# Chunk sums of the softmax on POOL, projection three tiles ahead, and an expert's weight split moved into the second attention pass

## The diff under test

In the second pass POOL adds the two key chunks of the exponents, one pair of heads at a time, and the product with the ones runs over that sum once. The high part of the quotient moves from DVE to ACT, the low part from POOL to DVE, two groups later. Quarters 2 and 3 of the first expert's weights are loaded ahead of the second pass and split during it in eight pieces of 512 columns (groups 1 to 8 on ACT, 2 to 9 on DVE); quarters 0 and 1 are loaded into the raw buffers during the pass and split between the projection's tiles. The transposes come three tiles behind the projection, the gate four, with four buffers for `x3`.

```diff
@@ SyncE
+            for q in range(2, WQ):
+                sp.wait_ge(wq_lo_ready, DC)
+                load_quarter(0, q)
             for q in range(2):
-                sp.wait_ge(wq_lo_ready, DC)
+                sp.wait_ge(hi_piece, PIECES * (q + 1))
+                sp.wait_ge(lo_piece, PIECES * (q + 1))
                 load_quarter(0, q)
...
-                if i in (1, 2, 6, 7):
-                    n = (1, 2, 6, 7).index(i)
-                    sp.wait_ge(hi_split, n + 1)
-                    sp.wait_ge(lo_split, n + 1)
-                    load_quarter((n + 2) // WQ, (n + 2) % WQ)
+                if i in (4, 5):
+                    sp.wait_ge(hi_split, i - 3)
+                    sp.wait_ge(lo_split, i - 3)
+                    load_quarter(1, i - 4)
@@ POOL
             for n in range(B * NWIN * DC):
-                pool.wait_ge(oT_hi_ready, n + 1)
-                pool.tensor_tensor(out=oT_lo[:, out_slot(n), :], in0=o_f[:, n % 2, :],
-                                   in1=oT_hi[:, out_slot(n), :].bitcast(F32), op=ALU.subtract).then_inc(oT_lo_ready, 1)
+                if n >= 2:
+                    pool.wait_ge(pv_done, n - 1)
+                for pair in range(2):
+                    heads = slice(2 * pair, 2 * pair + 2)
+                    pool.wait_ge(exp_done, 2 * n + pair + 1)
+                    pool.tensor_tensor(out=pair_sum[:, n % 2, heads], in0=probsT[:, n % 2, heads, 0, :],
+                                       in1=probsT[:, n % 2, heads, 1, :], op=ALU.add).then_inc(pair_summed, 1)
@@ ACT
+            def split_hi_piece(p):
+                q, c = 2 + p // PIECES, p % PIECES
+                act.wait_ge(raw_loaded[q % 2], 16)
+                act.activation(w_hi[:, q * QCOLS + c * PIECE:q * QCOLS + (c + 1) * PIECE],
+                               w_raw[:, q % 2, c * PIECE:(c + 1) * PIECE], ACT.Copy).then_inc(hi_piece, 1)
...
+            def keep_oT_hi(n):
+                act.wait_ge(o_ready, n + 1)
+                act.activation(oT_hi[:, out_slot(n), :], o_f[:, n % 2, :], ACT.Copy).then_inc(oT_hi_ready, 1)
+
             for n in range(B * NWIN * DC):
                 exponents(n)
+                if 1 <= n <= 2 * PIECES:
+                    split_hi_piece(n - 1)
+                if n >= 2:
+                    keep_oT_hi(n - 2)
+            for n in range(B * NWIN * DC - 2, B * NWIN * DC):
+                keep_oT_hi(n)
...
-                if i in (0, 1, 4, 6):
-                    split_hi(0, (0, 1, 4, 6).index(i), 0)
+                if i in (1, 2):
+                    split_hi(0, i - 1, 0)
@@ DVE
+            def keep_oT_lo(n):
+                dve.wait_ge(oT_hi_ready, n + 1)
+                dve.tensor_tensor(oT_lo[:, out_slot(n), :], o_f[:, n % 2, :], oT_hi[:, out_slot(n), :].bitcast(F32),
+                                  ALU.subtract).then_inc(oT_lo_ready, 1)
+
+            def split_lo_piece(p):
+                q, c = 2 + p // PIECES, p % PIECES
+                cols = slice(q * QCOLS + c * PIECE, q * QCOLS + (c + 1) * PIECE)
+                dve.wait_ge(hi_piece, p + 1)
+                dve.tensor_tensor(w_lo[:, cols], w_raw[:, q % 2, c * PIECE:(c + 1) * PIECE], w_hi[:, cols].bitcast(F32),
+                                  ALU.subtract).then_inc(lo_piece, 1)
+
             def keep_heads(n):
                 dve.wait_ge(pv_done, n + 1)
                 own.then(dve.reciprocal(sum_inv[:, n % 2, :], banks[n % 2][:, WIN:]))
                 if n >= 2:
+                    keep_oT_lo(n - 2)
                     dve.wait_ge(oT_lo_ready, n - 1)
                 dve.tensor_tensor(o_f[:, n % 2, :], banks[n % 2][:, 0:WIN], sum_inv[:, n % 2, :],
                                   ALU.mult).then_inc(o_ready, 1)
-                dve.wait_ge(o_ready, n + 1)
-                dve.tensor_copy(oT_hi[:, out_slot(n), :], o_f[:, n % 2, :]).then_inc(oT_hi_ready, 1)
 
             for n in range(B * NWIN * DC):
                 keep_heads(n)
+                if 2 <= n <= 2 * PIECES + 1:
+                    split_lo_piece(n - 2)
+            for n in range(B * NWIN * DC - 2, B * NWIN * DC):
+                keep_oT_lo(n)
...
-                if i >= 1:
-                    copy_x3T(i - 1)
-                if i in (1, 2, 5):
-                    split_lo(0, (1, 2, 5).index(i), 0)
-            copy_x3T(NT - 1)
-            split_lo(0, 3, 0)
+                if i >= LAG:
+                    copy_x3T(i - LAG)
+                if i in (3, 4):
+                    split_lo(0, i - 3, 0)
+            for i in range(NT - LAG, NT):
+                copy_x3T(i)
@@ PE
-                for part in range(2):
-                    for a in range(2):
-                        for h in range(4):
-                            col = (4 * g + h) * HD
-                            side = v_sb[:, b * AT + w + a, col:col + HD] if part == 0 else ones_sum[:]
-                            last = pe.matmul(banks[n % 2][h * HD:(h + 1) * HD, part * WIN:(part + 1) * WIN], side,
-                                             probsT[:, n % 2, h, a, :], start=(a == 0), stop=(a == 1))
+                for a in range(2):
+                    for h in range(4):
+                        col = (4 * g + h) * HD
+                        pe.matmul(banks[n % 2][h * HD:(h + 1) * HD, 0:WIN], v_sb[:, b * AT + w + a, col:col + HD],
+                                  probsT[:, n % 2, h, a, :], start=(a == 0), stop=(a == 1))
+                pe.wait_ge(pair_summed, 2 * n + 2)
+                for h in range(4):
+                    last = pe.matmul(banks[n % 2][h * HD:(h + 1) * HD, WIN:], ones_sum[:], pair_sum[:, n % 2, h, :],
+                                     start=True, stop=True)
                 last.then_inc(pv_done, 1)
...
-                if i >= 2:
-                    turn_x3(i - 2)
-                if i >= 3:
-                    gate(i - 3)
+                if i >= LAG:
+                    turn_x3(i - LAG)
+                if i >= LAG + 1:
+                    gate(i - LAG - 1)
```

More of the change, by code:

```diff
@@ L63 @@
 TC = SLOT_TILES + 1
+X3_SLOTS = 4
+LAG = 3
 WQ = 4
@@ L66 @@
 QCOLS = WCOLS // WQ
+PIECES = 4
+PIECE = QCOLS // PIECES
 def perceiver_layer(nc, x_in, ctx_in, lens_in, w_in, b_in, g_res, g_init, w_qkv, b_qkv, w_out, b_out,
@@ L190, in perceiver_layer @@
         probsT = place("probsT", [P, 2, 4, 2, WIN], F32, BIG)
+        pair_sum = place("pair_sum", [P, 2, 4, WIN], F32, BIG + 72 * K)
         oT_hi = place("oT_hi", [P, B * NWIN * 4, WIN], F32R, MID)
@@ L199, in perceiver_layer @@
         w_gate_sb = small("w_gate_sb", [P, DC, E], F32)
-        x3 = place("x3", [P, 2, D], F32, MID + 24 * K)
-        x3T = place("x3T", [P, 2, DC, P], F32, MID + 28 * K)
+        x3 = place("x3", [P, X3_SLOTS, D], F32, MID + 24 * K)
+        x3T = place("x3T", [P, 2, DC, P], F32, MID + 32 * K)
         ROUTE = BIG + 110 * K
@@ L314, in perceiver_layer @@
             sem(n) for n in ("scores_ready", "max_taken", "max_ready", "max_turned", "maxT_ready", "slot_ones_ready"))
-        shifted, exp_done, pv_done, o_ready, oT_hi_ready = (
-            sem(n) for n in ("shifted", "exp_done", "pv_done", "o_ready", "oT_hi_ready"))
+        shifted, exp_done, pair_summed, pv_done, o_ready, oT_hi_ready = (
+            sem(n) for n in ("shifted", "exp_done", "pair_summed", "pv_done", "o_ready", "oT_hi_ready"))
         oT_lo_ready, w_out_hi_ready, w_out_lo_ready = sem("oT_lo_ready"), sem("w_out_hi_ready"), sem("w_out_lo_ready")
@@ L320, in perceiver_layer @@
             sem(n) for n in ("x3_var", "x3_scale", "x3_ready", "x3_turned", "x3T_ready", "gated"))
-        x3_stored = [sem("x3_stored0"), sem("x3_stored1")]
+        x3_stored = [sem(f"x3_stored{r}") for r in range(X3_SLOTS)]
         route_consts, gap2_ready, gap2_exp, ranks_asked, ranked, casts_ready, cast_done, tables_ready, routed = (
@@ L328, in perceiver_layer @@
         raw_loaded = [raw_loaded, sem("raw_loaded1")]
+        hi_piece, lo_piece = sem("hi_piece"), sem("lo_piece")
         b1_loaded = [sem("b1_loaded0"), sem("b1_loaded1")]
@@ L426, in _ @@
                 sp.wait_ge(x3_ready, i + 1)
-                sp.dma_start(x3_dram[i * P:(i + 1) * P, :], x3[:, i % 2, :]).then_inc(x3_stored[i % 2], 16)
+                sp.dma_start(x3_dram[i * P:(i + 1) * P, :], x3[:, i % X3_SLOTS, :]).then_inc(x3_stored[i % X3_SLOTS], 16)
                 if i == 0:
                     sp.dma_start(x3_dram[T:T + P, :], x_res[:, 0, :]).then_inc(x2_stored, 16)
-                if i in (1, 2, 6, 7):
-                    n = (1, 2, 6, 7).index(i)
-                    sp.wait_ge(hi_split, n + 1)
-                    sp.wait_ge(lo_split, n + 1)
-                    load_quarter((n + 2) // WQ, (n + 2) % WQ)
+                if i in (4, 5):
+                    sp.wait_ge(hi_split, i - 3)
+                    sp.wait_ge(lo_split, i - 3)
+                    load_quarter(1, i - 4)
             def load_b1(t, r, first=False):
@@ L477, in _ @@
             sp.wait_ge(tables_ready, 1)
-            for r in range(2):
```

(63 more changed lines are left out.)

## The computation

```python
# part 2: local attention, windows of 256 rows, stride 128, 16 heads of 32
qkv = (layernorm(x) @ w_qkv + b_qkv)            # 512 -> 3 * 512
scores = q @ k.T / sqrt(32)                     # per window and head, 256 x 256
o = softmax(scores) @ v
x = x + (o @ w_out + b_out)[:, :512]
# part 3: mixture of 8 experts, the best 2 of each row
y = layernorm(x)
logits = y @ Wg                                 # decides the rows of each expert
h = relu(y @ W1[e] + b1[e]);  out = h @ W2[e] + b2[e]     # 512 -> 1024 -> 512
x = x + sum_e(score_e * out_e)
```

## The kernel as it stood

| what | before |
| --- | --- |
| time, median of 3 runs | 519.19 us (515.8 to 520.53) |
| the profiled execution's own time | 515.37 us |
| its span | 513.1 us |
| busy, share of the span | PE 90%, DVE 63%, ACT 40%, POOL 29% |
| value products of three groups in a row begin, in the chain | 150.02, 153.19, 156.37 us |
| value products of the last group end | 198.41 us |
| logits copied, start of the routing | 237.88 us |
| 150 to 190 us: PE busy in each 10 us, granted clock | 10.00 us, 1.00 |
| 140 to 150 us: the same | 7.78 us, 1.00 |
| 230 to 240 us: the same | 5.78 us, 0.65 |

### One profiled run, no edit

The page is one execution under the profiler, slowest core; times in us unless marked ns, Lnnn a source line. Parts: engine busy times, 40 slices in busy tenths (PEclk is TensorE's granted clock), DMA queues, the critical chain, the costliest instruction groups (busy, mean ns, idle before and its releaser), DMA issues.

```text
span 513.1 us, 10075 instructions
## 1 busy us (share of the span) xinstructions
PE 460.4 (90%) x3130; PEld 364.4 (71%) x3131; DVE 323.1 (63%) x465; ACT 204.8 (40%) x259; POOL 149.2 (29%) x196
## 2 busy tenths in 40 slices
PE   3899989999989999884289999999999999999971
PEld 3786567788756666774268888787888888888860
DVE  6957867837747777866766666666336675465310
ACT  4779942011036662432054534454135442441110
POOL 2496870000002223323110342224223444222111
PEclk9999999999999999995589999999999999999987
DMA  8970040000000000656277889897547788679320
GB/s 297 403 291 0 1 159 7 0 1 2 0 3 1 3 3 22 212 218 225 74 246 251 270 266 257 267 268 252 152 110 222 260 260 266 171 224 295 100 47 13
DMA packets 32715, 78.51 MB, mean 153 GB/s; under 512 B 5152, under 2 KB 5152, under 8 KB 32672
## 3 DMA queue, kind: packets, MB, share of 16 engines
q1 hardware_dynamic: 27392, 68.19, 38.2%
q0 software_dynamic: 4336, 9.44, 9.3%
q10 hardware_dynamic: 944, 0.33, 0.2%
HBM read 69.29 MB, written 9.44 MB: 153 GB/s over the span
## 4 chain that ended last, share of the span: by engine, by line
PE 71%; DVE 13%; DMA 5%; issue 4%; ACT 3%; POOL 1%; SPq 1%; ACTq 0%; DVEq 0%; POOLq 0%
PE bank L1852 17%; PE head_banks L1870 16%; PE bank L1745 5%; DVE neg_max L1281 4%; PE head_banks L1699 4%; PE head_banks L1726 3%; PE head_banks L1570 3%; DMA w_raw<-in_L_ffn_W_dram 3%; DVE w_lo L1306 3%; PE head_banks L1798 3%; PE head_banks L1882 3%; PE bank L1685 2%; ACT w_hi L958 2%; PE head_banks L1581 2%; PE bank L1674 2%
## 5 line engine op out<-in xcount | busy, mean ns | idle before, releaser
L1306 DVE TENSOR_TENSOR w_lo<-w_raw,w_hi 128x2048 f32 (+1 forms) x32 | 72.7, 2293 | 19.9 <-ACT w_hi L958 19.9
L958 ACT ACTIVATE w_hi<-w_raw 128x2048 f32 (+1 forms) x32 | 60.4, 1911 | 11.2 <-DMA w_raw<-in_L_ffn_W_dram 7.0
L1870 PE MATMUL head_banks<-w_hi,hT_hi 128*128 x152 | 61.6, 405 | 3.1 <-DVE hT_lo L1468 3.1
L1852 PE MATMUL bank<-w_hi,xT_hi 128*128 (+1 forms) x152 | 61.8, 407 | 1.7 <-issue 1.1
L1870 PE MATMUL head_banks<-w_hi,hT_lo 128*128 x152 | 60.2, 396 | 0.0
L1870 PE MATMUL head_banks<-w_lo,hT_hi 128*128 x152 | 59.9, 394 | 0.0
L1852 PE MATMUL bank<-w_lo,xT_hi 128*128 (+1 forms) x152 | 59.8, 393 | 0.0
L1281 DVE TENSOR_REDUCE neg_max<-head_banks 128x8 f32<-128x2048 f32 x16 | 36.7, 2292 | 19.5 <-PE head_banks L1699 19.5
L1852 PE MATMUL bank<-w_hi,xT_lo 128*128 (+1 forms) x152 | 47.4, 393 | 0.0
L1001 ACT ACTIVATE y_sb<-y_sb,score_col 128x512 f32<-128x512 f32 x16 | 11.6, 724 | 87.6 <-DVE y_sb L1483 87.6
L621 POOL TENSOR_TENSOR oT_lo<-o_f,oT_hi 128x256 fp32r<-128x256 f32 x16 | 11.7, 729 | 116.7 <-DVE oT_hi L1318 116.7
(11 more groups left out here) (277 smaller groups left out, 950.3 us busy)
## 6 DMA issues: line engine op xcount, KB each, us to landing
w_raw<-in_L_ffn_W_dram SPq DMA_DIRECT2D x34, 1024.0 KB, 5.9
b_row<-in_L_ffn_b_dram SPq DMA_DIRECT2D x20, 512.0 KB, 5.1
b_row<-in_L_ffn_b_dram SPq DMA_DIRECT2D x20, 256.0 KB, 4.4
ctx_sb<-in_ctx_dram SPq DMA_DIRECT2D x2, 2048.0 KB, 14.9
wq_raw<-in_L_attn_w_qkv_dram SPq DMA_DIRECT2D x4, 768.0 KB, 17.5
out_dram<-x_res SPq DMA_DIRECT2D x8, 256.0 KB, 4.2
x_rows<-x SPq DMA_DIRECT2D x8, 256.0 KB, 3.0
x_res<-in_x_dram SPq DMA_DIRECT2D x7, 256.0 KB, 7.5
```

The source lines that it names most:

```text
L958: act.activation(w_hi[:, bass.ds(base + q * QCOLS, QCOLS)], w_raw[:, q % 2, :], ACT.Copy).then_inc(hi_split, 1)
L1306: dve.tensor_tensor(w_lo[:, bass.ds(base + q * QCOLS, QCOLS)], w_raw[:, q % 2, :], w_hi[:, bass.ds(base + q * QCOLS, QCOLS)].bitcast(F32), ...
L1852: last = pe.matmul(banks[a], x_part[:, k, :], w[:, bass.ds(s + k * H + a * 512, 512)], start=(k == 0 and x_part is xT_hi and w is w_hi), s ...
L1870: last = pe.matmul(banks[4], h_part[:, k, :], w[:, bass.ds(s + DC * H + k * D, D)], start=(k == 0 and h_part is hT_hi and w is w_hi), stop ...
```

## A guess before measuring

Mutually exclusive POOL adds and VectorE low parts and pieces, instead of TensorE, were to bound the second pass: 8 us more there, 6 us less in the projection, sum +2 us. Predicted 521 us, range 512 to 529.

## Timing with the edit

Slower: a run takes 0.57% more time than it did.

The kernel takes 520.51 us (median of 20 runs, 518.32 to 525.42) against 518.89 us before (20 runs, 514.37 to 522.82). The medians differ by 1.6 us; the ratio, which is taken over fast runs alone, is 1.0057, with a 95% interval of 1.0034 to 1.008: about 3 us slower, within 1%. The profiled execution took 520.50 us, its span is 518.6 us.

The account below looks back on a forecast made before the run.

Parts of the forecast that it names:

- the collision: Second pass: POOL's adds, VectorE's low parts and pieces exclude each other, at least 3.7 us a group with a piece.
- the projection's saving: From the second pass's end to the logits: 33 to 34 us instead of 39.5 us, 6 us saved.
- The sum of the pass: Second pass: eight groups at 4.2 us, eight at 3.4 us, 61 us, finally about 59 us, 8 us more than before.
- a short start: Second pass: the deduction that takes the groups' 61 us to about 59 us.
- VectorE's own instructions: Second pass: VectorE's work without waits, 2.7 us a group without a piece, 3.4 us with one.
- the tail: Last part of the stretch to the logits, after eight projections with transposes and gates between them: about 6 us.
- The strongest way to the other side: Second pass: adds and pieces fall into each other's gaps, the pass stays at 51 us, kernel 513 us; faster 0.25.

## Afterwards

### Why the kernel is about 3 us slower: the collision was as predicted, the projection's saving was put too high

The main cause of the outcome: in the second attention pass POOL's adds and VectorE's instructions with both operands in SBUF shut each other out, and with a piece of the weight split in the group as well, VectorE's queue becomes the pass's limit and carries those waits. The pass grew by 7.9 us (52.9 to 60.8), the projection gave back 4.4 us.

**The collision.** It was predicted that adds, low parts and pieces exclude each other, because a small POOL instruction beside a weight split had taken 1.85 us where it takes 0.26. That is shown. With the adds taken out and all else of the change left in, the low part went from a median of 0.84 us to 0.42, the piece from 1.11 us on average to 0.68, the pass from 60.8 to 52.9 us, and the kernel came to 0.9908 of the time before. With the adds left in and only one operand of the low part moved to PSUM, it took 0.42 us every time and the pass 55.0 us. In the Trainium skill, SBUF — State Buffer, Who interferes with whom has this rule: a VectorE instruction with two inputs in SBUF contends with a POOL instruction that reads SBUF, one with at most one such input does not, unless it is in a mode that uses two ports. Both halves agree with these traces (up to 1.36 us against 0.42).

**Neither part costs the pass anything alone.** From its first scores to the first projection the pass takes 52.9 us before the change, 52.9 with all of the change but the adds, 49.2 with the adds but without the pieces, and 60.8 with both. Without the adds TensorE takes 3.17 us a group, and VectorE, piece included, 3.19 us: it just keeps up. The adds shorten TensorE's group to 2.74 us at best; without pieces VectorE then has time to spare, and the few waits of the low part (0.05 to 0.3 us) fall into it. With both it has none, and each of its waits stands on the chain. In the changed kernel the low parts lost 7.7 us in the fourteen of them between 150 and 212 us (13.6 us busy, less 14 times 0.42), the pieces 3.5 us (8.9 us, less 8 times 0.68):

```profile
L1346 DVE TENSOR_TENSOR oT_lo<-o_f,oT_hi 128x256 fp32r<-128x256 f32 x14 | 13.6, 973 | 0.5
...
L1354 DVE TENSOR_TENSOR w_lo<-w_raw,w_hi 128x512 fp32r<-128x512 f32 x8 | 8.9, 1113 | 0.0
```

**The sum of the pass.** The prediction put a group with a piece at 4.2 us and the others at 3.4 us, took some 2 us off for a short start, and came to 8 us more than before; +7.9 us was measured. The eight groups with a piece took 4.18 us each, and they make up the whole of it. The other seven steps from reciprocal to reciprocal took 3.1 us on average: 2.74 and 2.98 us ahead of the pieces, up to 3.52 us behind them, 2.58 us at the end. So 3.4 us was too much for them, and the 2 us, for which no sum was given, made up for it. (VectorE's own instructions add up to 2.6 and 3.3 us a group, not to the 2.7 and 3.4 us of the prediction, and overlap a little at their ends; nothing hangs on that.) Nor do 3.4 us hold in general: adds and low parts without pieces take 2.86 us a group. That the groups behind the pieces reach 3.52 us comes of the low part's wait: the low part lasts 1.36 us there, and where it lasted 0.42 us, with its operand in PSUM, they took 2.59 us. Why the wait stays so long once the pieces are done is read from the traces; no run tested it by itself. ACT waits for the quotient before it makes the high part, much longer than where the adds stood alone (changed kernel, then that one, 150 to 212 us: us in total, times, longest):

```profile
ACT oT_hi L980 <- DVE o_f L1364: 18.0, 12, 2.5
```

```profile
ACT oT_hi L960 <- DVE o_f L1336: 4.5, 2, 2.3
```

The exponents come behind the high part in ACT's program order, the adds behind the exponents, and so an add begins just ahead of the next low part (198.37 against 198.56 us).

**The projection: the step that was mis-sized.** It was put at 33 to 34 us, 6 us less than before; it took 35.0 us, 4.4 us less. The prediction counted one of VectorE's weight splits on the chain of the projection before. The chain shows two, at 207.89 and 224.96 us, 2.28 us each, and one of ACT, 1.89 us:

```profile
207.89 2.28 DVE w_lo L1306
...
224.96 2.28 DVE w_lo L1306
...
230.86 1.89 ACT w_hi L958
```

After the change none is there, and TensorE works through to the end of the last projection in 26.6 us, a little less than the 27 to 28 us that the prediction left for this part. The term that failed is the tail behind that: put at about 6 us, it took 8.5 us. Of the excess 1.65 us are the clock's: the last two gates ran at a granted clock of 0.50, the lower of its two levels, and took 3.23 us for sixteen products, as before the change, where eight took 0.79 us earlier in the same stretch. In the 5.2 us before them TensorE was busy for 4.6 us, at 0.97; why the clock fell there, and where the other 0.9 us of the tail come from, no run shows. With the transposes two tiles behind instead of three the stretch took 34.7 us, with the last gates at 0.85 and 1.15 us shorter. So the longer distance, which the prediction did not price by itself, brings between nothing and some 0.9 us (an estimate), and most of the saving is that of the splits; with adds alone, where all splits stayed, the projection took 39.5 us as before.

**The strongest way to the other side** was that adds and pieces fall into each other's gaps and the kernel ends at 513 us, 6 us less than before. It did not happen with both. With either one left out the kernel did get faster, by 3 to 4 us (512.5 and 513.1 us, against 516.4 us of the kernel before beside them).

### What to carry to other kernels

Before work goes to POOL beside a busy VectorE, count the VectorE instructions that have both operands in SBUF, and ask who will be the limit once they wait: while VectorE has spare time the collisions cost little (adds alone: 0.9947 of the time before), and when it is the limit each one is on the chain. Two moves that each gain can lose together when they draw on the same spare time, so time them apart as well: here the adds alone were faster (0.9947), so was the rest of the change without them (0.9908), and both together were slower (1.0057). An operand in PSUM frees a VectorE instruction from POOL (0.42 us against up to 1.36).

### What the runs showed of the hardware that was not expected

The exclusion works both ways within one group: POOL's add, 1.26 us at least, took up to 1.73 us, and the low part up to 1.36 us. And the granted clock in the first stage differed between executions that run the same instructions there. From 20 to 40 us it was 1.00 in two of the six profiled executions, and in both the second pass began at 145.5 us; in the other four it was 0.98, 0.91, 0.83 and 0.74, and the pass began at 148.5, 148.7, 148.2 and 149.3 us. (In the first two of these it was low ahead of 20 us as well: 0.94 and 0.91 from 0 to 20 us.) These 2.7 to 3.8 us are as large as the whole effect of the change, so one profile against another does not show it; the stages do. The two early executions are of the kernel before and of one made from it, the four late ones of the changed kernel and of those made from it, so six executions do not rule out that the change has a part in this. But the stages behind it add up to +2.8 us for the change and to -3.8 us for the change without the adds, nearer to the ratios (+3.0 and -4.8 us) than with it.
